# Mamba's small steps moved between ScalarE, VectorE and TensorE, and eight filler products in place of twelve at two layer norms

## The chip, the cores and the metric

The kernel runs one program on all 8 cores of one Trainium2 chip. The batch is split, 8 images to a core, and no core waits for another. The metric is the device time of the slowest core in microseconds (us). Below, PE is TensorE, DVE is VectorE, ACT is ScalarE, POOL is GpSimd, and SP is the queue of SyncE, from which all loads are issued.

## The reference, cut to what matters

A vision tower: a tokenizer with a deformable convolution, then Mamba, a routed feed-forward layer, rotary attention and experts, each on a layer norm of the sum so far. The change touches Mamba and the two layer norms that work on all tokens at once, ahead of Mamba and ahead of the routed layer.

```python
h = h + L0_attn(_layernorm(h))          # Mamba, below, forward and backward over an image
h = h + L0_ffn(_layernorm(h))           # routed layer
...
xz = h @ in_w.T;  u, z = jnp.split(xz, 2, axis=-1)
u = silu(conv_b + sum(conv_w[:, k] * up[:, k:k+Ls, :] for k in range(4)))
dbl = u @ xproj_w.T                     # 12 columns for dt, 16 for B, 16 for C
delta = jax.nn.softplus(dt @ dt_w.T + dt_b)
A = -jnp.exp(A_log)
hst = exp(delta * A) * hst + (delta * u) * B     # a scan over the positions, 16 states
y = sum over the states of (hst * C)
y = (y + u * Dp) * silu(z);  out = y @ out_w.T
```

## The kernel before

A core has 288 tokens: 8 images of 36 positions. Mamba's 384 channels are 3 tiles of 128 partitions (`DT`), and the 16 states in two directions make 32 units (`UNITS`). A unit `n` is one state of one direction, for all channels and tokens at once, 128 x 864 elements. It takes these steps, each on an engine of its own:

- ACT: `decays(n)`, three exponentials, which write the decay of the unit into `hs`. There are two buffers for it (`HS_RING`), so that unit n waits until unit n-2 has been used.
- POOL: `bu`, the input of the scan, from the product `du` of delta and u and a row of B. There are four buffers (`RING`).
- DVE: `scan(n)`, the recurrence itself, then for 22 of the units (`own`) the product with the row of C, `times_c(n)`. The other 10 units (`pooled`: 1, 4, 7 and so on) have that product made by POOL.
- PE: `total(n)` or `total_pooled(n)`, which adds the product into `ps_y` in PSUM.

The delta of the forward direction is a softplus in pieces: `absolute`, `exponential` and `logarithm` on ACT, then `softplus` and `times_u` on DVE, for each of the three tiles `k`. So that one scan can run over all images without a carry from one into the next, `starts_far` adds 1e30 to delta at each image's first position, and the decay there becomes zero. It comes after `times_u` and ahead of the decays.

Between the first units stand steps for the backward direction: the gates z (products `gates` on PE, `copy_gates` on ACT), the second convolution (`other_conv(k)` on PE, `copy_conv(k)` on ACT) with its SiLU, `xproj(1)` on PE, `rows(1)` on ACT and `dt_rows(1)` on DVE (both read what `xproj(1)` wrote), `dt_(1)` on PE, `other_parts` and `other_softplus` on ACT, `other_steps` on DVE, and `skips(1)` on PE. At which unit each stands in its engine's program is written out by hand, in lines such as `if n == 5:`. Every engine works through its program in order, so an instruction that waits holds up all that stand behind it. SP loads the rows of B and C for each unit into rings of eight.

Two functions of ScalarE that stand in different tables need a table load between them. SiLU has another table than the exponential and the logarithm (`EXP_LN`), and a copy, an absolute value and an addition go with any of them.

`layer_norm` computes statistics on DVE, a root on ACT, the scaled tokens on DVE, then turns them on PE into `ps_t`. While PE would have nothing to do it runs `warm_up`: products of the identity with itself into the same bank, ahead of `pe.wait_ge(normed, TILES)`, with the count as its last argument. PE makes two passes for each product of this type.

## Time and profile before

| what | us |
|---|---|
| median of 3 runs | 341.11 (340.86 to 341.36) |
| the profiled execution, its own time | 339.61 |
| its span on the slowest cores (4 and 5) | 338.3 |
| spans of the other cores | 334.5 to 337.4 |
| PE busy on core 5 | 283.3 (84%) |
| DVE busy | 232.7 (69%) |
| ACT busy | 158.2 (47%) |
| POOL busy | 108.0 (32%) |

The page is that of core 5. The busy shares are means over stages with different limits: between the first scan at 107.2 us and the end of the last C product at 200.4 us DVE has work nearly all the time and POOL not much less, while PE leads in the stages before and after. The row of the page with the granted clock of PE in 40 slices of 8.46 us has digits below 9 in several of the slices within Mamba:

```profile
PE   8897699796896959895665587997999889899997
DVE  0969996971447876999999984292635585559651
POOL 1000000000207985979999902530120370000000
PEclk9979979799996996787999999996999999999999
```

A slice is read by its place: slice 12 begins at 101.5 us, and slices 15 to 18 cover 126.9 to 160.7 us. Mamba's layer norm begins at about 84.7 us on this core, its first scan at 107.2 us, and the next layer norm at 207.05 us.

### The profile page before, as it was taken

Reading aid. Unit: us, or ns where it says so; the run is one execution under the profiler, and the core shown is the slowest. Engines: PE = TensorE matmul, PEld = TensorE weight load, DVE = VectorE, ACT = ScalarE, POOL = GpSimd, SP = SyncE. Lnnn points to the kernel's source line nnn. Section 1 sums busy time; section 2 is a strip of 40 time slices with the busy share of each in tenths; the row PEclk is TensorE's granted clock in tenths of the full one; section 3 lists DMA queues with packets and bytes.
Section 4 is the critical chain, followed back from the end, with each engine's and each line's share of the span. In section 5 each row is a group of like instructions: output and inputs, shape, how many; then the busy total and the mean of one; then the engine's idle time right before and its main releaser. Section 6 shows DMA issues by size and latency. Waiting matters only on the chain. (4 is left out here: it accounts for less than half of the span.)

```text
span 338.3 us, 4992 instructions; the slowest of 8 cores (334.5 to 338.3 us)
## 1 busy us (share of the span) xinstructions
PE 283.3 (84%) x1824; PEld 201.0 (59%) x1824; DVE 232.7 (69%) x401; ACT 158.2 (47%) x317; POOL 108.0 (32%) x80
## 2 busy tenths in 40 slices
PE   8897699796896959895665587997999889899997
PEld 7466578595764724452222246676878468677665
DVE  0969996971447876999999984292635585559651
ACT  2879965500465673744544442632253244443210
POOL 1000000000207985979999902530120370000000
PEclk9979979799996996787999999996999999999999
DMA  6866930000005993689798000000000000000000
GB/s 140 200 140 164 226 92 29 28 15 0 2 15 120 275 245 45 128 170 170 142 221 184 1 0 0 2 21 10 0 3 0 0 16 14 2 1 2 0 0 26
DMA packets 19367, 24.11 MB, mean 71 GB/s; under 512 B 6567, under 2 KB 16062, under 8 KB 19216
## 3 DMA queue, kind: packets, MB, share of 16 engines
q1 hardware_dynamic: 19344, 23.81, 31.7%
q8 instruction: 14, 0.23, 0.3%
q14 instruction: 9, 0.07, 0.1%
HBM read 23.00 MB, written 0.33 MB: 69 GB/s over the span
## 5 line engine op out<-in xcount | busy, mean ns | idle before, releaser
L1248 POOL TENSOR_TENSOR mb_bu<-mb_du,mb_b_row 128x864 f32<-128x864 f32 x31 | 61.5, 2011 | 1.9 <-DVE mb_du L1280 1.9
L1066 PE MATMUL mb_ps_y<-mb_prod,ident 128*128 128x512 f32 (+1 forms) x88 | 42.3, 611 | 22.7 <-DVE mb_prod L1305 22.7
L1297 DVE TENSOR_TENSOR_SCAN mb_hs<-mb_hs,mb_bu 128x864 f32<-128x864 f32 x22 | 42.9, 1949 | 3.2 <-ACT mb_hs L1179 3.1
L1066 PEld LDWEIGHTS mb_ps_y<-mb_prod,ident 128*128 128x128 f32 x88 | 16.8, 208 | 46.3 <-DVE mb_prod L1305 32.9
L431 PE MATMUL tok_ring<-tok_wts,tok_stem_pt 120*32 120x432 f32 (+1 forms) x240 | 37.4, 584 | 2.3 <-DVE tok_wts L667 2.3
L432 PE MATMUL tok_ring<-tok_wts,tok_stem_pt 120*32 120x144 f32 (+1 forms) x240 | 35.3, 307 | 0.0
L1179 ACT ACTIVATE mb_hs<-mb_free,mb_a_neg 128x288 f32<-128x288 f32 x48 | 20.1, 472 | 21.7 <-DVE mb_prod L1305 18.6
L432 PEld LDWEIGHTS tok_ring<-tok_wts,tok_stem_pt 120*32 120x32 f32 (+1 forms) x240 | 28.0, 118 | 3.5
L798 POOL TENSOR_TENSOR R<-R,mb_x 96x576 f32<-96x576 f32 x1 | 1.4, 1401 | 88.3 <-ACT mb_x L778 88.3
L1179 ACT ACTIVATE mb_hs<-mb_delta,mb_a_neg 128x288 f32<-128x288 f32 x48 | 21.5, 491 | 12.5 <-DVE mb_prod L1305 5.9
L667 DVE TENSOR_TENSOR tok_wts<-tok_wts,tok_coords_b 120x2880 f32<-120x2880 f32 (+3 forms) x12 | 25.9, 2158 | 0.4
L2101 PE MATMUL exp_ps<-ahead_eln_feat,w_exp_w 96*128 96x288 f32 x96 | 24.7, 411 | 0.2 <-DVE exp_hh L2252 0.2
L542 ACT ACTIVATE tok_wts<-tok_coords_b,tok_pix_xy 120x576 f32<-120x576 f32 x35 | 24.7, 769 | 0.0
L1305 DVE TENSOR_TENSOR mb_prod<-mb_hs,mb_c_row 128x864 f32<-128x864 f32 x22 | 23.3, 1057 | 0.8
L1234 POOL TENSOR_TENSOR mb_prod_p<-mb_kept,mb_c_row 128x864 f32<-128x864 f32 x10 | 20.1, 2006 | 5.2 <-DVE mb_kept L1297 5.1
L2101 PEld LDWEIGHTS exp_ps<-ahead_eln_feat,w_exp_w 96*128 96x128 f32 x96 | 17.8, 190 | 6.4 <-issue 1.2
L1297 DVE TENSOR_TENSOR_SCAN mb_kept<-mb_hs,mb_bu 128x864 f32<-128x864 f32 x10 | 19.5, 1947 | 1.8 <-ACT mb_hs L1179 1.8
L431 PEld LDWEIGHTS tok_ring<-tok_wts,tok_stem_pt 120*32 120x32 f32 (+1 forms) x240 | 16.0, 114 | 3.1 <-DVE tok_wts L667 3.1
L663 DVE TENSOR_SCALAR tok_wts<-tok_wts 120x2880 f32<-120x2880 f32 (+3 forms) x12 | 13.8, 1154 | 3.5 <-ACT tok_wts L542 3.5
L1066 PE MATMUL mb_ps_y<-mb_prod_p,ident 128*128 128x512 f32 (+1 forms) x40 | 16.1, 526 | 0.0
L2180 ACT ACTIVATE exp_h<-exp_ps,w_exp_b 128x288 f32<-128x288 f32 (+1 forms) x14 | 6.2, 497 | 16.9 <-PE exp_ps L2101 16.9
L549 ACT ACTIVATE tok_sampled<-tok_ring 128x432 f32<-128x432 f32 x8 | 4.2, 524 | 19.6 <-PE tok_ring L432 19.6
(409 smaller groups left out, 582.5 us busy)
## 6 DMA issues: line engine op xcount, KB each, us to landing
mb_c_row<-bc_scratch SPq DMA_DIRECT2D x31, 144.0 KB, 8.6
mb_b_row<-bc_scratch SPq DMA_DIRECT2D x30, 144.0 KB, 7.6
tok_coords_b<-offset_scratch SPq DMA_DIRECT2D x7, 540.0 KB, 8.0
w_exp_w<-in_e_w SPq DMA_DIRECT2D x6, 384.0 KB
tok_w_dcn<-in_dcn_w SPq DMA_DIRECT2D x1, 1152.0 KB, 8.1
w_mlp_w<-in_ffn_w SPq DMA_DIRECT2D x2, 576.0 KB
tok_patches<-in_patches SPq DMA_DIRECT2D x6, 168.0 KB, 4.2
w_inp_w<-in_in_w SPq DMA_DIRECT2D x1, 576.0 KB
```

The lines of the kernel that those rows point to most:

```text
L431: pe.matmul(out[c * QUAD:(c + 1) * QUAD, 0:MAIN], lhs, w[0:rows, k, 0:MAIN], start=k == 0, stop=k == KT - 1)
L432: last = pe.matmul(out[CHUNKS * QUAD:P, c * REST:(c + 1) * REST], lhs, w[0:rows, k, MAIN:SMP], start=False, stop=k == KT - 1 and c == CHUN ...
L542: last = act.activation(y.rearrange("p (h s) -> p h s", h=2) if n == 0 else y, src, ACT.Abs, bias=pix_xy[:, 1 + k:2 + k])
L663: dve.tensor_scalar(y[:, a:b, :], y[:, a:b, :], 1.0, 1.0, ALU.min, ALU.subtract).then_inc(haty_done, 1)
L667: dve.tensor_tensor(w, w, coords_b[:, n, 1, :].unsqueeze(1).to_broadcast([PT, b - a, SMP]), ALU.mult).then_inc(wts_done, 1)
L1066: last = pe.matmul(ps_y[:, at_cols], ident[:], flat(x)[:, at_cols], start=n == 0, stop=n == UNITS - 1)
L1179: last = act.activation(hs[n % HS_RING][:, k * TOK:(k + 1) * TOK], (delta, delta1)[d][:, k, :], ACT.Exp, scale=a_neg[:, k, s:s + 1])
L1234: pool.tensor_tensor(prod_p[i % 2][:], kept[i % 2][:], c_row[n % ROW_RING][:].unsqueeze(1).to_broadcast([P, DT, TOK]), ALU.mult).then_inc( ...
L1248: pool.tensor_tensor(bu[n % RING][:], du[d][:], b_row[n % ROW_RING][:].unsqueeze(1).to_broadcast([P, DT, TOK]), ALU.mult).then_inc(bu_done, 1)
L1297: dve.tensor_tensor_scan(o, a, x, 0.0, ALU.mult, ALU.add).then_inc(scan_done, 1)
L1305: dve.tensor_tensor(prod[i % 2][:], hs[n % HS_RING][:, 0:YCOLS].rearrange("p (k t) -> p k t", t=TOK), c_row[n % ROW_RING][:].unsqueeze(1). ...
L2101: last = pe.matmul(bank[g][0:rows(q), 0:TOK], lhs, featT[:, h, :], start=h == 0, stop=h == 1)
```

## The change

In Mamba:

1. `starts_far` goes from DVE to ACT. DVE's three instructions go; ACT gets three with the value from a small tile `far`, which POOL sets once, each right ahead of the first unit's decay of its tile.
2. ACT's chain for the forward delta is put in another order, with the table load ahead of `rows(0)`.
3. `copy_gates` stands behind the first unit's three decays, where it stood between the first and the second. The three `copy_conv` stand behind the decays of units 1, 2 and 3; they stood behind those of 1, 2 and 2.
4. The SiLU of the second convolution, with its two table loads, goes from unit 3 to unit 6; `xproj(1)` from unit 5 to 6, `dt_(1)` from 7 to 8, `skips(1)` from 9 to 11, `dt_rows(1)` from 6 to 8, `rows(1)` from 7 to 9, `other_parts` from 10 to 11, `other_softplus` from 11 to 12, and `other_steps` from 12 to 13.

In both calls of `layer_norm`, 8 fillers stand where 12 stood.

```diff
-            warm_up(pe, ps_t[0], ident, 12)
+            warm_up(pe, ps_t[0], ident, 8)
...
-                if n == 5:
+                if n == 6:
                     xproj(1)
-                if n == 7:
+                if n == 8:
                     dt_(1)
-                if n == 9:
+                if n == 11:
                     skips(1)
...
+            def starts_far(k):
+
+                act.wait_ge(du_done, k + 1)
+                starts = delta[:, k, 0:TOK:POS]
+                act.activation(starts, starts, ACT.Identity, bias=far[:]).then_inc(far_added, 1)
...
                 for k in range(DT):
+                    if n == 0:
+                        starts_far(k)
                     if d == 0:
-                        act.wait_ge(delta_done, min(k + 1 + (n == 0), DT))
-                    if n == 0 and k == 1:
-                        copy_gates()
+                        act.wait_ge(far_added, k + 1)
...
+            act.preload_act_table_set(EXP_LN)
             rows(0)
-            act.preload_act_table_set(EXP_LN)
...
                 decays(n)
-                if n == 1:
-                    copy_conv(0)
-                if n == 2:
-                    copy_conv(1)
-                    copy_conv(2)
-                if n == 3:
+                if n == 0:
+                    copy_gates()
+                if 1 <= n <= DT:
+                    copy_conv(n - 1)
+                if n == 6:
...
-            def starts_far(k):
-
-                dve.wait_ge(du_done, k + 1)
-                starts = delta[:, k, 0:TOK:POS]
-                dve.tensor_scalar(starts, starts, FAR, None, ALU.add).then_inc(delta_done, 1)
...
-                if n == 6:
+                if n == 8:
                     dt_rows(1)
-                if n == 12:
+                if n == 13:
                     other_steps()
```

ACT's program from the copy of the B and C rows (`mb_dbl`) to the last logarithm of the forward delta, before:

```order
L1142 ACTIVATE mb_dbl<-mb_hs 32x288
L1189 ACT_TABLE_LOAD
L1190 ACTIVATE w_scn_a_log<-w_scn_a_log 128x48
L1146 ACTIVATE mb_delta<-mb_hs 128x288 x2
L1150 ACTIVATE mb_delta<-mb_delta 128x288
L1146 ACTIVATE mb_delta<-mb_hs 128x288
L1150 ACTIVATE mb_delta<-mb_delta 128x288
L1154 ACTIVATE mb_delta<-mb_delta 128x288
L1150 ACTIVATE mb_delta<-mb_delta 128x288
L1154 ACTIVATE mb_delta<-mb_delta 128x288 x2
```

And the same place now:

```order
L1195 ACT_TABLE_LOAD
L1143 ACTIVATE mb_dbl<-mb_hs 32x288
L1197 ACTIVATE w_scn_a_log<-w_scn_a_log 128x48
L1147 ACTIVATE mb_delta<-mb_hs 128x288
L1151 ACTIVATE mb_delta<-mb_delta 128x288
L1147 ACTIVATE mb_delta<-mb_hs 128x288
L1155 ACTIVATE mb_delta<-mb_delta 128x288
L1151 ACTIVATE mb_delta<-mb_delta 128x288
L1147 ACTIVATE mb_delta<-mb_hs 128x288
L1155 ACTIVATE mb_delta<-mb_delta 128x288
L1151 ACTIVATE mb_delta<-mb_delta 128x288
L1155 ACTIVATE mb_delta<-mb_delta 128x288
```

The table load has gone ahead of the copy, and the first logarithm (L1154, now L1155) from sixth to fourth in the chain.

ACT's program from the first decay (L1179, written to `mb_hs`) to the second convolution's SiLU, before:

```order
L1179 ACTIVATE mb_hs<-mb_delta,mb_a_neg 128x288
L1133 ACTIVATE mb_z_gate<-mb_free 128x864
L1179 ACTIVATE mb_hs<-mb_delta,mb_a_neg 128x288 x5
L1137 ACTIVATE mb_u<-mb_free,w_scn_cols 128x288
L1179 ACTIVATE mb_hs<-mb_delta,mb_a_neg 128x288 x3
L1137 ACTIVATE mb_u<-mb_free,w_scn_cols 128x288 x2
L1179 ACTIVATE mb_hs<-mb_delta,mb_a_neg 128x288 x3
L1213 ACT_TABLE_LOAD
L1213 ACTIVATE mb_u<-mb_u 128x864
L1214 ACT_TABLE_LOAD
```

And now, from the last of the three far additions (`mb_far`):

```order
L1161 ACTIVATE mb_delta<-mb_delta,mb_far 128x8
L1186 ACTIVATE mb_hs<-mb_delta,mb_a_neg 128x288
L1134 ACTIVATE mb_z_gate<-mb_free 128x864
L1186 ACTIVATE mb_hs<-mb_delta,mb_a_neg 128x288 x3
L1138 ACTIVATE mb_u<-mb_free,w_scn_cols 128x288
L1186 ACTIVATE mb_hs<-mb_delta,mb_a_neg 128x288 x3
L1138 ACTIVATE mb_u<-mb_free,w_scn_cols 128x288
L1186 ACTIVATE mb_hs<-mb_delta,mb_a_neg 128x288 x3
L1138 ACTIVATE mb_u<-mb_free,w_scn_cols 128x288
L1186 ACTIVATE mb_hs<-mb_delta,mb_a_neg 128x288 x9
L1220 ACT_TABLE_LOAD
L1220 ACTIVATE mb_u<-mb_u 128x864
```

The far addition is new here, the gates' copy (`mb_z_gate`) has gone behind the third decay, each convolution copy (`mb_u`) has a unit's decays behind it, and nine more decays stand ahead of the table load.

PE's program at units 5 to 7, where `mb_prod` and `mb_prod_p` are the totals, `w_scn_w_x` is `xproj(1)` and `w_scn_w_dt` the start of `dt_(1)`, before:

```order
L1066 MATMUL mb_ps_y<-mb_prod,ident 128x512
L1066 MATMUL mb_ps_y<-mb_prod,ident 128x352
L1013 MATMUL mb_free<-mb_u,w_scn_w_x 64x288 x3
L1066 MATMUL mb_ps_y<-mb_prod,ident 128x512
L1066 MATMUL mb_ps_y<-mb_prod,ident 128x352
L1066 MATMUL mb_ps_y<-mb_prod_p,ident 128x512
L1066 MATMUL mb_ps_y<-mb_prod_p,ident 128x352
L1030 MATMUL mb_free<-mb_dbl,w_scn_w_dt 128x288
L1030 MATMUL mb_free<-mb_dbl,w_scn_w_dt 128x224
```

And now:

```order
L1067 MATMUL mb_ps_y<-mb_prod,ident 128x512
L1067 MATMUL mb_ps_y<-mb_prod,ident 128x352
L1067 MATMUL mb_ps_y<-mb_prod,ident 128x512
L1067 MATMUL mb_ps_y<-mb_prod,ident 128x352
L1014 MATMUL mb_free<-mb_u,w_scn_w_x 64x288 x3
L1067 MATMUL mb_ps_y<-mb_prod_p,ident 128x512
L1067 MATMUL mb_ps_y<-mb_prod_p,ident 128x352
L1067 MATMUL mb_ps_y<-mb_prod,ident 128x512
L1067 MATMUL mb_ps_y<-mb_prod,ident 128x352
L1031 MATMUL mb_free<-mb_dbl,w_scn_w_dt 128x288
```

`xproj(1)` has gone behind one more total.

## Rows read from the trace of the kernel before

**Rows 1.** The cores: span, and mean granted clock.

```profile
core 1: 334.7 us, clock 0.957
...
core 5: 338.3 us, clock 0.939
core 6: 337.4 us, clock 0.944
```

**Rows 2.** DVE of core 5 in time: start, us, instruction, [idle before <-releaser].

```profile
101.71 0.46 DVE L1262 SCALAR_TENSOR_TENSOR mb_delta<-mb_hs,mb_delta 128x288 f32<-128x288 f32 x1 [0.75 <-ACT mb_delta L1154]
...
107.22 1.97 DVE L1297 TENSOR_TENSOR_SCAN mb_hs<-mb_hs,mb_bu 128x864 f32<-128x864 f32 x1 [1.77 <-ACT mb_hs L1179]
...
116.62 1.97 DVE L1297 TENSOR_TENSOR_SCAN mb_hs<-mb_hs,mb_bu 128x864 f32<-128x864 f32 x1 [1.28 <-ACT mb_hs L1179]
...
121.52 1.96 DVE L1297 TENSOR_TENSOR_SCAN mb_kept<-mb_hs,mb_bu 128x864 f32<-128x864 f32 x1 [1.84 <-ACT mb_hs L1179]
...
132.53 0.45 DVE L1258 COPY mb_dbl<-mb_free 12x288 f32<-12x288 f32 x1 [3.15 <-PE mb_free L1013]
...
201.76 1.31 DVE L1356 TENSOR_TENSOR mb_y<-mb_ps_y,mb_z_gate 128x288 f32<-128x288 f32 x3 [1.32 <-PE mb_ps_y L1066]
```

**Rows 3.** ACT of core 5 in time.

```profile
97.69 0.40 ACT L1142 ACTIVATE mb_dbl<-mb_hs 32x288 f32<-32x288 f32 x1 [1.10 <-PE mb_hs L1013]
98.11 1.28 ACT L1189 ACT_TABLE_LOAD   x1
99.40 0.24 ACT L1190 ACTIVATE w_scn_a_log<-w_scn_a_log 128x48 f32<-128x48 f32 x1
...
104.98 0.51 ACT L1179 ACTIVATE mb_hs<-mb_delta,mb_a_neg 128x288 f32<-128x288 f32 x1 [2.31 <-DVE mb_delta L1273]
105.48 0.89 ACT L1133 ACTIVATE mb_z_gate<-mb_free 128x864 f32<-128x864 f32 x1
```

**Rows 4.** PE of core 5 in time.

```profile
98.53 0.40 PE L1026 MATMUL mb_hs<-mb_dbl,w_scn_w_dt 13*128 13x288 f32 x1
...
106.43 8.38 PE L1004 MATMUL mb_free<-mb_u_pre,diag_taps 128*128 128x288 f32 x24 [3.11 <-ACT mb_z_gate L1133]
```

**Rows 5.** Stretches of core 5: us; busy PE, PEld, DVE, ACT, POOL; PEclk; DMA.

```profile
84.70:87.70 3.00, 2.85 (x25) 2.66 (x25) 2.54 (x13) 0.21 (x1) 0.00 (x0) 1.00 0.02 5
103.40:106.40 3.00, 0.00 (x0) 0.00 (x0) 2.02 (x6) 1.42 (x3) 2.06 (x4) 0.72 0.33 107
...
126.00:131.00 5.00, 4.52 (x7) 1.93 (x8) 3.35 (x3) 1.35 (x3) 5.00 (x3) 0.50 0.80 121
```

**Rows 6.** A stretch of core 6, with the first norm's fillers.

```profile
86.40:90.90 4.50, 4.46 (x26) 4.49 (x27) 2.54 (x13) 0.21 (x1) 0.00 (x0) 0.62 0.01 4
```

**Rows 7.** A stretch of core 6, with its second convolution's first part.

```profile
109.80:113.80 4.00, 4.00 (x9) 3.02 (x10) 3.17 (x3) 2.03 (x5) 4.00 (x3) 0.50 0.96 168
```

**Rows 8.** DVE of core 6 in time.

```profile
115.65 1.97 DVE L1297 TENSOR_TENSOR_SCAN mb_hs<-mb_hs,mb_bu 128x864 f32<-128x864 f32 x1
...
119.53 1.97 DVE L1297 TENSOR_TENSOR_SCAN mb_hs<-mb_hs,mb_bu 128x864 f32<-128x864 f32 x1 [0.82 <-ACT mb_hs L1179]
...
132.74 0.45 DVE L1258 COPY mb_dbl<-mb_free 12x288 f32<-12x288 f32 x1 [0.45 <-PE mb_free L1013]
```

**Rows 9.** DVE of core 1 in time.

```profile
118.95 1.96 DVE L1297 TENSOR_TENSOR_SCAN mb_kept<-mb_hs,mb_bu 128x864 f32<-128x864 f32 x1 [0.94 <-ACT mb_hs L1179]
...
128.90 0.45 DVE L1258 COPY mb_dbl<-mb_free 12x288 f32<-12x288 f32 x1 [2.09 <-PE mb_free L1013]
```

**Rows 10.** The page, parts 5 and 6: busy, mean ns; KB and us to landing.

```profile
L1248 POOL TENSOR_TENSOR mb_bu<-mb_du,mb_b_row 128x864 f32<-128x864 f32 x31 | 61.5, 2011 | 1.9 <-DVE mb_du L1280 1.9
...
L1297 DVE TENSOR_TENSOR_SCAN mb_hs<-mb_hs,mb_bu 128x864 f32<-128x864 f32 x22 | 42.9, 1949 | 3.2 <-ACT mb_hs L1179 3.1
...
L1305 DVE TENSOR_TENSOR mb_prod<-mb_hs,mb_c_row 128x864 f32<-128x864 f32 x22 | 23.3, 1057 | 0.8
...
mb_c_row<-bc_scratch SPq DMA_DIRECT2D x31, 144.0 KB, 8.6
```

More of the change, by code:

```diff
@@ L888, in mamba @@
         diag, skip_diag = diags.taps, diags.skip
+        far = m.sb("far", [P, 1])
         a_neg = m.sb("a_neg", [P, DT, N_STATE])
@@ L907, in mamba @@
         own = [n for n in range(UNITS) if n not in pooled]
-        a_exp, a_done, ones_set = m.sems("a_exp a_done ones_set")
+        a_exp, a_done, ones_set, far_set, far_added = m.sems("a_exp a_done ones_set far_set far_added")
         u_mm, conv_mm, silu_done, item_mm, item_copied, z_done, tap_done = m.sems(
@@ L1168, in decays @@
                 if d == 1:
-                    act.wait_ge(delta_done, DIR1)
+                    act.wait_ge(delta_done, 1)
                 if n - HS_RING in pooled:
@@ L1187, in _ @@
                 silu(k)
+            act.preload_act_table_set(EXP_LN)
             rows(0)
-            act.preload_act_table_set(EXP_LN)
             act.activation(a_log[:], a_log[:], ACT.Exp).then_inc(a_exp, 1)
             absolute(0)
+            exponential(0)
             absolute(1)
-            exponential(0)
+            logarithm(0)
+            exponential(1)
             absolute(2)
-            exponential(1)
-            logarithm(0)
+            logarithm(1)
             exponential(2)
-            logarithm(1)
             logarithm(2)
             act.wait_ge(a_done, 1)
+            act.wait_ge(far_set, 1)
             for n in range(UNITS):
@@ L1214, in _ @@
                     act.preload_act_table_set(EXP_LN)
-                if n == 7:
+                if n == 9:
                     rows(1)
-                if n == 10:
+                if n == 11:
                     other_parts()
-                if n == 11:
+                if n == 12:
                     other_softplus()
@@ L1226, in _ @@
                 pool.memset(dbl[d][0:B_ROW, :], 1.0).then_inc(ones_set, 1)
+            pool.memset(far[:], FAR).then_inc(far_set, 1)
             def times_c(n):
@@ L1331, in _ @@
                 dve.tensor_copy(row[:], bank).then_inc(row_copied, 1)
-            softplus(0)
-            times_u(0)
-            softplus(1)
-            starts_far(0)
-            times_u(1)
-            softplus(2)
-            starts_far(1)
-            times_u(2)
-            starts_far(2)
+            for k in range(DT):
+                softplus(k)
+                times_u(k)
             for n in range(UNITS):
```

## The prediction, made before the changed kernel ran

> **What bounds the kernel now.** Begin with the cores: they don't wait for each other, the time is the slowest one's, and core 6 lies only 0.9 us under core 5 while core 1 lies 3.6 us under it [rows 1]. Then read DVE in time on core 5. From the first scan on it has the next instruction ready nearly always, so Mamba lasts as long as DVE's work plus DVE's waits, and a wait removed there is time removed if no other takes its place. There are four such waits: 1.77 us ahead of the first scan, 1.28 and 1.84 for a decay at units 3 and 4, and 3.15 for the products of `xproj(1)` [rows 2]. Then ACT and PE in time tell who was late in each of them [rows 3, 4]. Last come the stretches with the granted clock: PE stood still for 3 us before the second convolution, and the clock fell there [rows 5]. A result within 0.2% of the median (0.7 us) counts as no change below.
>
> **The start of the scans.** ACT's chain for the forward delta could not begin before its table was loaded: the copy of the rows at 97.69, then the load to 99.39, then the small exponential at 99.40 [rows 3]. The copy had waited 1.10 us [rows 3], and the 1.28 us load now lies mostly in that wait: it ends about 0.2 us after the copy could have begun. PE's first delta product ends at 98.53 + 0.40 = 98.93 [rows 4], so the first `absolute` starts near 99.0 where it stood behind the small exponential at 99.40 + 0.27 = 99.67, a step of 0.7. The first logarithm is fourth in the chain and not sixth, which with steps of a third of a microsecond and one dependent step of 0.45 makes it end at 100.5; it ended just before 101.71, where DVE had waited 0.75 us for it [rows 2]. DVE's three pairs (`softplus`, `times_u`, 0.46 us each as in [rows 2]) follow the logarithms with no far addition between them, and the last is done near 103.3. ACT then has three far additions, each taken as 0.24 us like the 128x48 exponential [rows 3] (a 128x8 tile is less work, a value from memory perhaps more, so 0.2 to 0.5 each), and three decays at 0.5. The last addition waits for 103.3, so the third decay ends at 104.4, and the gates' copy of 0.89 us [rows 3] is behind it and no longer ahead. POOL's three small products end at 104.2 by the same distance from `times_u`. The first scan starts at 104.45, not at 107.22 [rows 2]: **2.8 us less**, between 2.0 with the dear additions and 3.1.
>
> Here the Trainium skill speaks against the change. The trace has the table load at 1.28 us and the next activation 0.01 us after it [rows 3]. The Trainium skill ("ScalarE: Activation LUTs", What ACT_TABLE_LOAD costs) gives about 1283 ns for the load and about 1380 ns more for a drain, 2.66 us for every switch. By that rule the load would end 1.4 us later than I have it, and 1.4 of the 2.8 us would be lost; the trace shows no such drain, and I go by the trace.
>
> **The waits behind it.** Two convolution copies no longer stand together, and the SiLU with its two loads (2 x 1.28 + 0.93, the load as in [rows 3]) no longer stands between two decays that DVE wants at once. At unit 6 it follows the pooled unit 4, when ACT is a unit ahead. Counted forward with DVE's pace of some 2.96 us for an own unit (a scan of 1.95 and a product of 1.06 [rows 10], which overlap by 0.05) and 1.87 for a pooled one, the decay of unit 7 is late by 0.4 us. That stands in place of 1.28 and 1.84. The wait of 3.15 us was for PE at half clock (0.50 in that stretch [rows 5]), with `xproj(1)` and its copy after neighbouring units. Eight passes of about 280 columns took 4.0 us at that clock [rows 7], so 0.5 each, and 0.25 at the full one: a total (1728 columns) 1.5 us and the six passes of `xproj(1)` 1.5. Both now start behind unit 6's product, and the copy on DVE stands behind units 7 and 8, 4.8 us later, which covers 3.0. The 3.15 us go whole; with the clock down 6.0 us stand against 4.8, and some 1 us is left. `other_steps` one unit later still leaves POOL two units for its first backward product, and costs nothing.
>
> What is late next is the first convolution's copy. It now stands ahead of unit 2's decays, and that convolution starts when the gates' copy ends: at 105.2 and not 106.43 [rows 4]. If the clock falls as before, at about 104.7 (0.72 over the stretch [rows 5]), eight passes take until 108.7, the decays end at 110.5, and DVE, free at 109.3, waits 1.2 us. With the clock up it waits nothing. Behind it DVE needs C rows, which take 8.6 us to land [rows 10]. The first eight are loaded as early as before and wanted 2 to 7 us sooner. No wait of before was for a row, but how near one came these rows don't say: 0 to 1 us, and I take 0.
>
> Sum for core 5: 2.8 + (0.1 + 1.28 + 1.84 + 3.15 - 1.2 - 0.4) = **7.5 us** less. The 0.1 is a small gap before unit 2.
>
> **The other cores decide.** Core 1 kept its clock and had waits of 0.94 and 2.09 only [rows 9]: 2.8 + 3.0 - 0.4 = 5.4. Core 6 had its clock at 0.50 in the convolutions, the whole of the first one taking 4 us [rows 7]. There PE is late with the gates themselves, so the first convolution starts no sooner, and unit 2 can be scanned at 115.65 as before [rows 8]: the 2.8 us are lost in a wait at units 1 and 2. Only what comes after is won: 0.82, about 1.85 as on core 5, and 0.45 [rows 8], less 0.4: 2.7. So without the fillers core 5 goes to 330.8, core 1 to 329.3, and core 6 to 337.4 - 2.7 = 334.7, the slowest. The slowest core gains 3.6 us.
>
> **The fillers.** With the clock up, 24 passes take 2.85 us [rows 5], about what DVE needs for the norm, so transposes wait for DVE and fewer fillers save nothing. On core 6 the clock was down for most of them, and they filled the 4.5 us [rows 6]. There the transposes waited for fillers, and a third fewer saves up to 1.5 us. Against it PE now rests 0.9 us more, twice. The trace of before doesn't show what that does, so both ends: nothing, or a clock that is lower through the 4 us ahead of it, at half speed 2 us lost, at either norm. The nearest row for a rest that cost the clock is 3 us long [rows 5]. I take -1.4 for core 6 at the first norm and +1.4 at the second for a fall on some core, since with eight cores one will have it: together 0.
>
> The Trainium skill ("TensorE: Matmul & The Clock Gate", Part 1) has the throttled state as the default which activity releases, and the trace agrees in kind: 0.72 over the 3 us of rest and 1.00 over the fillers of core 5 [rows 5]. By that rule alone every cut filler is a risk and none a gain.
>
> So the profiled execution would go from 339.61 us (1.3 over its span of 338.3) to some 336.0. The median of the runs lies 1.5 above that execution; those runs had slow phases more often, as on cores 4 and 5, which gain most, so I take 0.9 us more for them: 341.1 - 4.5 = **336.6 us**.
>
> **Rivals.**
> A, the forecast: 336.6, its own range 335.0 to 338.6.
> B, the full gain: the slowest core has the short wait for the convolution, and both norms keep their clock. For it: cores 4 and 5 were the slowest and gain 7.5. Against it: core 6 is close. 341.1 - 7 = 334.1.
> C, less gain: PE's clock is low behind the first norm on a core that also has the slow convolution. The 12 passes of the in-projection at 0.5 and not 0.25 are 3 us: 339.6. For it: core 6 had slow fillers there already [rows 6], and fewer products now stand before the transposes. Against it: it saves 1.5 us at the same place.
> D, slower: the same fall, but lasting through all of PE's work from the first norm to `xproj(0)`, 34 passes with in-projection, convolution and `xproj(0)`, 8.5 us at full speed and 17 at half. It decides from the point where the loss on the slowest core passes its 3.6 us gain. Price: 8.5 less 1.5 less 3.6 is about 3.4, so 344.5. For it: the clock stayed at 0.50 over 4 us of unbroken convolution [rows 7]. Against it: no core shows it low for 17 us.
> E, the change doesn't do what it says: DMA or POOL takes DVE's place. POOL's products of 2.01 us x31 [rows 10] and ten more of the same leave it 82 us against DVE's 87, so it may cost 1 us at most: 337.6, inside A's range.
>
> F, the moved table load keeps ACT longer than its 1.28 us, by the 1.4 us of the drain named above: 338.0, inside A's range too. Against it stands the 0.01 us gap in [rows 3].
>
> **How the numbers follow.** A 0.55 (E in it with 0.04, F with 0.02), B 0.18, C 0.17, D 0.06, and 0.04 for gains and losses that cancel within 0.2%. Faster: A, B and nearly all of C, 0.89; same 0.04; slower 0.07. The range leaves out D and a little of B and C: 333.4 to 339.8, and A's own stands above.
>
> **What would show it.** First scan 6.8 us after `dt_rows(0)`, not 9.5. Waits of DVE: none for PE ahead of `dt_rows(1)`, under 0.6 before unit 7, 0 or 1.2 or about 3 before unit 2 according to the clock. The stretch from the first C product on unchanged at 7.8 us for three units. Transposes at both norms waiting for DVE on every core. Wrong would be: an extra gap behind the earlier table load; DVE waiting for C rows; a granted clock of 0.5 during the in-projection or the qkv products of the slowest core.

## The result, and the profile after

The changed kernel took 336.43 us (median of 4 runs, 334.92 to 336.84), and the kernel before 340.99 us in the same comparison: a ratio of 0.9858, with a 95% interval of 0.9825 to 0.9892. The forecast was 336.6. In some executions of every kernel, the one before too, the cores of one die show a lower clock from start to end and take some per cent longer: the ratios and the means of cores below leave such executions and dies out, the medians don't (four of e4's six runs are such). The profiled execution took 334.92 us, and its slowest core is now core 6. Its span and mean granted clock:

```profile
core 6: 333.6 us, clock 0.944
```

The page of core 6, the busy times, the clock in 40 slices, and the lines that answer to [rows 10]:

```profile
PE 280.9 (84%) x1808; PEld 200.4 (60%) x1808; DVE 232.4 (70%) x398; ACT 159.3 (48%) x320; POOL 108.0 (32%) x81
...
PEclk9979979999797999996999997896799999999999
...
L1256 POOL TENSOR_TENSOR mb_bu<-mb_du,mb_b_row 128x864 f32<-128x864 f32 x31 | 61.6, 2016 | 3.0 <-DVE mb_du L1282 3.0
...
L1299 DVE TENSOR_TENSOR_SCAN mb_hs<-mb_hs,mb_bu 128x864 f32<-128x864 f32 x22 | 42.9, 1949 | 2.3 <-ACT mb_hs L1186 2.3
...
L1307 DVE TENSOR_TENSOR mb_prod<-mb_hs,mb_c_row 128x864 f32<-128x864 f32 x22 | 23.3, 1057 | 0.8
```

DVE and ACT do as much as before, and PE, with fewer fillers, 2.4 us less. The wait for decays ahead of scans has gone from 3.2 us on one core to 2.3, but the page is one of another core, and with the clock at another place. So read the cores in time. DVE of core 6, the rows that answer to [rows 2, 8]:

```profile
97.18 0.45 DVE L1266 COPY mb_dbl<-mb_hs 12x288 f32<-12x288 f32 x1 [2.85 <-PE mb_hs L1014]
...
101.47 0.75 DVE L1275 TENSOR_TENSOR mb_du<-mb_delta,mb_u 128x288 f32<-128x288 f32 x1
...
102.62 0.78 DVE L1275 TENSOR_TENSOR mb_du<-mb_delta,mb_u 128x288 f32<-128x288 f32 x1
104.38 1.97 DVE L1299 TENSOR_TENSOR_SCAN mb_hs<-mb_hs,mb_bu 128x864 f32<-128x864 f32 x1 [0.97 <-ACT mb_hs L1186]
...
110.64 1.97 DVE L1299 TENSOR_TENSOR_SCAN mb_hs<-mb_hs,mb_bu 128x864 f32<-128x864 f32 x1 [1.34 <-ACT mb_hs L1186]
...
124.84 1.96 DVE L1299 TENSOR_TENSOR_SCAN mb_kept<-mb_hs,mb_bu 128x864 f32<-128x864 f32 x1 [0.41 <-ACT mb_hs L1186]
...
129.66 0.43 DVE L1266 COPY mb_dbl<-mb_free 12x288 f32<-12x288 f32 x1
...
194.04 1.32 DVE L1352 TENSOR_TENSOR mb_y<-mb_ps_y,mb_z_gate 128x288 f32<-128x288 f32 x3 [1.32 <-PE mb_ps_y L1067]
...
208.29 1.12 DVE L1420 TENSOR_TENSOR fat_kb<-ffn_ps,w_msk_k 96x432 f32<-96x432 f32 x2 [4.34 <-PE ffn_ps L1641]
212.45 0.45 DVE L1662 COPY ffn_q<-ffn_ps 96x288 f32<-96x288 f32 x1 [3.04 <-PE ffn_ps L1641]
```

Cut at `dt_rows(0)` (97.18), the first scan (104.38) and `mb_y` (194.04), and set beside core 5 of before, which was the slowest there (97.69, 107.22 and 201.76 [rows 2], span 338.3):

| us | before, core 5 | after, core 6 |
|---|---|---|
| start to `dt_rows(0)` | 97.7 | 97.2 |
| to the first scan | 9.5 | 7.2 |
| to `mb_y` | 94.5 | 89.7 |
| to the end | 136.5 | 139.6 |
| sum | 338.3 | 333.6 |

Mamba gave 7.2 us, and the part behind it took 3.1 back. The waits of DVE for `ffn_ps` show where: 4.34 and 3.04 us. On cores 1, 3 and 5 the same two are 2.37 and 1.72, as on every core before; on core 0 of the changed kernel they are 3.81 and 1.96, a fall for a part of the stretch, worth 1.7 us. PE and the clock of core 6 (PE in time; then stretches, with the columns of [rows 5]):

```profile
99.50 3.41 PE L1047 MATMUL mb_free<-mb_feat,w_inp_w 96*128 96x288 f32 x16
...
202.55 0.70 PE L789 MATMUL fln_ps_t<-ident,fln_x 96*96 96x96 f32 x6 [1.24 <-DVE fln_x L751]
204.05 1.24 PE L1641 MATMUL ffn_ps<-ffn_norm,w_qkv_w 97*96 97x288 f32 x2 [0.79 <-ACT ffn_norm L771]
```

```profile
203.80:209.90 6.10, 5.85 (x13) 3.52 (x14) 1.27 (x3) 2.90 (x5) 3.06 (x4) 0.51 0.00 0
228.00:236.00 8.00, 8.00 (x28) 6.65 (x28) 2.08 (x8) 1.97 (x5) 0.00 (x0) 0.50 0.01 2
```

The qkv products ran at the lower of the clock's two levels, 1.2 GHz, and cost (4.34 - 2.37) + (3.04 - 1.72) = 3.3 us. The second stretch, at 228 us, is a fall of another kind. The kernel before has it too, in whole or in part on all eight cores; of the changed kernel's eight, cores 3, 6 and 7 have it. On core 5 of before:

```profile
232.00:236.00 4.00, 4.00 (x35) 3.36 (x31) 1.18 (x4) 0.69 (x4) 0.00 (x0) 0.50 0.02 4
```

Without any fall the part from `mb_y` to the end takes 133.1 to 133.6 us; each whole fall adds about 3.3. Before there was one (136.5), on core 6 now there are two (139.6). The one at 228 us is called the late fall below.

### The profile page after: what moved, and what is told of

The parts are those of the page before. It is cut to its first block and busy times, and to the rows that moved or that the text cites. A ratio compares the mean times of both kernels' runs of the same rounds, so it can differ in the third digit from the quotient of the medians.

```text
span 333.6 us, 4960 instructions; the slowest of 8 cores (327.9 to 333.6 us)
## 1 busy us (share of the span) xinstructions
PE 280.9 (84%) x1808; PEld 200.4 (60%) x1808; DVE 232.4 (70%) x398; ACT 159.3 (48%) x320; POOL 108.0 (32%) x81
## 5 line engine op out<-in xcount | busy, mean ns | idle before, releaser
L1256 POOL TENSOR_TENSOR mb_bu<-mb_du,mb_b_row 128x864 f32<-128x864 f32 x31 | 61.6, 2016 | 3.0 <-DVE mb_du L1282 3.0
L1067 PE MATMUL mb_ps_y<-mb_prod,ident 128*128 128x512 f32 (+1 forms) x88 | 38.9, 567 | 21.7 <-DVE mb_prod L1307 21.7
L1067 PEld LDWEIGHTS mb_ps_y<-mb_prod,ident 128*128 128x128 f32 x88 | 15.7, 195 | 43.1 <-DVE mb_prod L1307 31.4
L431 PE MATMUL tok_ring<-tok_wts,tok_stem_pt 120*32 120x432 f32 (+1 forms) x240 | 35.8, 562 | 2.4 <-DVE tok_wts L667 2.4
L432 PE MATMUL tok_ring<-tok_wts,tok_stem_pt 120*32 120x144 f32 (+1 forms) x240 | 33.7, 298 | 0.0
L432 PEld LDWEIGHTS tok_ring<-tok_wts,tok_stem_pt 120*32 120x32 f32 (+1 forms) x240 | 27.2, 115 | 3.0
L1307 DVE TENSOR_TENSOR mb_prod<-mb_hs,mb_c_row 128x864 f32<-128x864 f32 x22 | 23.3, 1057 | 0.8
L431 PEld LDWEIGHTS tok_ring<-tok_wts,tok_stem_pt 120*32 120x32 f32 (+1 forms) x240 | 15.4, 112 | 3.2 <-DVE tok_wts L667 3.2
L1067 PE MATMUL mb_ps_y<-mb_prod_p,ident 128*128 128x512 f32 (+1 forms) x40 | 17.3, 557 | 0.0
L468 PE MATMUL tok_ps_dcn<-tok_w_dcn,tok_sampled 128*96 128x192 f32 x72 | 12.3, 328 | 0.7 <-ACT tok_sampled L549 0.7
```

The costliest lines, as they stand in the source:

```text
L431: pe.matmul(out[c * QUAD:(c + 1) * QUAD, 0:MAIN], lhs, w[0:rows, k, 0:MAIN], start=k == 0, stop=k == KT - 1)
L432: last = pe.matmul(out[CHUNKS * QUAD:P, c * REST:(c + 1) * REST], lhs, w[0:rows, k, MAIN:SMP], start=False, stop=k == KT - 1 and c == CHUN ...
L1067: last = pe.matmul(ps_y[:, at_cols], ident[:], flat(x)[:, at_cols], start=n == 0, stop=n == UNITS - 1)
L1256: pool.tensor_tensor(bu[n % RING][:], du[d][:], b_row[n % ROW_RING][:].unsqueeze(1).to_broadcast([P, DT, TOK]), ALU.mult).then_inc(bu_done, 1)
L1307: dve.tensor_tensor(prod[i % 2][:], hs[n % HS_RING][:, 0:YCOLS].rearrange("p (k t) -> p k t", t=TOK), c_row[n % ROW_RING][:].unsqueeze(1). ...
```

## The experiments

The time of a run is that of its slowest core, and which core that is hangs on where the clock falls. So beside each ratio I give a second number: the mean span of the cores, over all runs of a kernel, on dies where no core had a mean clock under 0.90. It rests on 28 to 128 cores that scatter by 1.6 to 2.8 us, and differences of half a microsecond mean little. Three chips gave 337.7, 337.7 and 338.1 for the kernel before, so kernels of different chips can be compared by it. The ratios can't be so well: on the chip of e9, e11 and e12 the kernel before had a median of 345.6 us, against 342.2 and 341.4 on the chips of e1 to e4 and of e5 to e7, so ratios from there look better than they are. The last two columns are means over the cores of the profiled execution alone (six of them for e2 and e9). "8 + 12" is 8 fillers at the first norm and 12 at the second.

| kernel | mean of cores | ratio to before (95%) | `dt_rows(0)` to `mb_y` | `mb_y` to the end |
|---|---|---|---|---|
| the kernel before | 337.7; 337.7; 338.1 | | 102.0 | 136.3 |
| the changed kernel, 8 + 8 | 331.6; again (e5) 331.2 | 0.9858; 0.9832 (0.9759 to 0.9905) | 96.9; 96.1 | 136.3; 135.6 |
| e1: 8 + 12 | 329.5 | 0.9755 (0.9692 to 0.9818) | 96.5 | 135.1 |
| e2: 12 + 12 | 330.7 | 0.9776 (0.9707 to 0.9844) | 97.7 | 134.5 |
| e3: kernel before, 8 + 8 | 338.1 | 0.9972 (0.9934 to 1.001) | 103.2 | 136.7 |
| e4: e1, copies one unit later | 328.9 | 0.9755 (0.9664 to 0.9847) | 96.0 | 135.0 |
| e6: e4, weights later | 328.8 | 0.974 (0.968 to 0.9799) | 96.0 | 134.7 |
| e7: start part alone, 12 + 12 | 336.2 | 0.9986 (0.9948 to 1.0024) | 102.4 | 135.1 |
| e9: unit moves alone, 12 + 12 | 331.7 | 0.9816 (0.971 to 0.9922) | 97.8 | 134.5 |
| e11: e6, last convolution later | 328.1 | 0.964 (0.9568 to 0.9713) | 95.5 | 135.0 |
| e12: e11 with 5 + 12 | 331.6 | 0.9798 (0.973 to 0.9866) | 95.4 | 134.8 |

e8 and e10 were run once each, for their profiles (341.20 and 335.14 us).

**e1, twelve fillers at the second norm.**

```diff
-            warm_up(pe, ps_t[0], ident, 8)
+            warm_up(pe, ps_t[0], ident, {"mln": 8, "fln": 12}[tag])
```

> The changed kernel with 12 fillers again at the second norm alone, 8 at the first. Theory A (the cut at the second norm costs: with 8 fillers PE rests longer ahead of the transposes, and the granted clock falls to 0.5 in the qkv products on most cores): the fall at 203 to 211 us goes on every core, DVE's waits for ffn_ps go from 4.3 and 3.0 us back to about 2.4 and 1.7 on cores 2, 4, 6 and 7, and the time falls by about 3 us, from 336.4 to about 333.4. Rival (the fall at the second norm belongs to the earlier end of Mamba or to chance, not to the fillers): the fall stays on some cores, waits of 4 us stay, and the time is within 1 us of 336.4.

Median 333.93 us. No core has the fall. DVE of core 0, and the transposes on PE of core 6, with 0.36 us of rest ahead of them where the changed kernel has 1.24:

```profile
205.93 1.12 DVE L1420 TENSOR_TENSOR fat_kb<-ffn_ps,w_msk_k 96x432 f32<-96x432 f32 x2 [2.37 <-PE ffn_ps L1641]
208.77 0.45 DVE L1662 COPY ffn_q<-ffn_ps 96x288 f32<-96x288 f32 x1 [1.72 <-PE ffn_ps L1641]
```

```profile
201.83 0.70 PE L789 MATMUL fln_ps_t<-ident,fln_x 96*96 96x96 f32 x6 [0.36 <-DVE fln_x L751]
```

Theory A held: 8 fillers at the second norm cost 2 us in the mean of the cores, and 2.5 in the median, where I had 3.

**e2, twelve at both: Mamba's moves alone.** The diff is the count 12 in place of 8 at both.

> Mamba's moves alone, with 12 fillers at both norms. Theory A (8 at the first norm save about 0.9 us on cores whose clock is low there, 12 at the second keep the clock): 0.5 to 1 us slower than the kernel with 8 and 12, so about 334.2, and still about 2 us faster than the changed kernel. DVE's wait for the first norm's transposes is 2.2 us again on the cold cores. Rival 1 (fillers do nothing at either norm): 336.4. Rival 2 (8 at the first norm lose more later, by a low clock from the in-projection on): faster than the kernel with 8 and 12, below 333.

Median 334.93 us, and the mean 1.2 above e1. The direction is that of theory A, but the gain of the 8 at the first norm is larger than the transposes show. DVE of core 2 in time, and PE's gates there:

```profile
90.14 0.57 DVE L758 TENSOR_SCALAR mb_feat<-mln_ps_t,w_mln_gb 96x288 f32<-96x288 f32 x1 [2.24 <-PE mln_ps_t L789]
...
114.08 1.97 DVE L1299 TENSOR_TENSOR_SCAN mb_hs<-mb_hs,mb_bu 128x864 f32<-128x864 f32 x1 [2.63 <-ACT mb_hs L1186]
```

```profile
101.65 5.60 PE L1047 MATMUL mb_free<-mb_feat,w_inp_w 96*128 96x288 f32 x16
```

The transposes come 0.9 us later than with 8 fillers (2.24 against 1.36). Over the in-projection the clock is 1.00 with either count, but over the gates it is at 0.59 on this core, and they take 5.60 us. The wait before unit 2 is 2.62 to 2.65 us on cores 2, 4 and 5. On core 6 of the changed kernel the clock stays at 1.00 over the gates, which take 3.41 us there as on all its cores, and the wait is 1.34. The two stretches, core 2 of e2 and core 6 of the changed kernel:

```profile
101.65:107.25 5.60, 5.59 (x17) 4.05 (x16) 4.48 (x9) 4.47 (x13) 3.21 (x4) 0.59 0.54 44
...
99.50:102.91 3.41, 3.41 (x17) 2.63 (x16) 3.27 (x8) 3.31 (x11) 1.41 (x2) 1.00 0.58 34
```

So on such a core fewer fillers save 0.9 us at the norm and 1.3 more in Mamba.

**e3, the filler cut alone.** `warm_up(pe, ps_t[0], ident, 8)` in the kernel before.

> The kernel before with 8 fillers at both norms and nothing else changed. Theory A: the first norm gives up to 0.9 us, the second costs about 3 us on the cores where the clock falls, so slower than before by 2 us, about 343. Rival (the fillers do not matter, or matter only together with Mamba's moves): 341, same as before, with no fall of the clock in the qkv products.

Median 341.29 us against 342.19, a ratio that can't be told from 1. Theory A missed. On none of the eight profiled cores did the clock fall in the qkv products; all have 2.37 and 1.72. PE rests 1.24 us ahead of the transposes there too, as long as in the changed kernel, so that rest alone doesn't bring the fall: the cut is harmful only together with Mamba's moves. In the mean the first norm's cut gave nothing here either (338.1 against 337.7).

**e5, the changed kernel once more**, beside e6 to e8 on their chip.

> The changed kernel itself once more, on the chip of the other runs of this call: 8 fillers at both norms. Theory A (with Mamba's moves, 8 fillers at the second norm let the clock fall in the qkv products on about half of the cores): DVE waits of 4.3 and 3.0 us for ffn_ps on at least three cores, and a mean of the undisturbed cores near 331.5, 2 us above that of 12 fillers there. Rival (the difference between 336.4 and 333.9 was one of chips): no such fall, a mean of the cores near 329.5.

Median 336.46 us, mean 331.2, against 329.5 in e1. The fall is there on six of eight cores, on four of them only in part (3.8 and 1.9 us); waits of 4.3 and 3.0 came on two cores, where I had at least three. The cores of both profiles sort themselves: eleven cores had less than 89.7 us from the first scan to `mb_y`, and all eleven fell, five of them in part; five had 90.0 us or more, and none did; nor did the eight cores of e3, with 90.9 or more. With 12 fillers at the second norm no core waited more than 2.8 us at the first of the two places, however short Mamba was. Why a shorter Mamba brings the fall stays open.

**e4, the convolution copies one unit later**, on e1.

```diff
-                if 1 <= n <= DT:
-                    copy_conv(n - 1)
+                if 2 <= n <= DT + 1:
+                    copy_conv(n - 2)
```

> 8 and 12 fillers, and each convolution copy stands one unit later on ScalarE: behind the decays of units 2, 3 and 4, not 1, 2 and 3. Theory A (the wait of 1.3 us before unit 2 comes from the first copy, which waits for the convolution and holds up unit 2's decays): the wait before unit 2 goes on cores 2, 4, 6 and 7 and 1, 3, the last C product ends 1.2 us earlier there, and the time falls by about 1.2 us against the kernel with 8 and 12 fillers, to about 332.2. Rival (the decays of unit 2 are late for another reason, or the time comes back as a wait for C rows by DMA, as core 5 of the changed kernel had with 2.1 us): a wait of the same size turns up at unit 2, 5 or 6, and the time stays within 0.4 us.

The ratio is that of e1, but it rests on two runs (334.16 and 334.53 us; the median of all six is 339.8), and the mean is 0.6 us below e1's, where I had 1.2. The trace says more: on six cores the wait before unit 2 is gone and Mamba takes 88.2 us from the first scan, where e1 has 88.2 only on two cores and 89.5 to 90.0 on six. On cores 0 and 1 the rival came, and Mamba took 90.3 and 90.6. DVE of core 0:

```profile
121.75 1.06 DVE L1307 TENSOR_TENSOR mb_prod<-mb_hs,mb_c_row 128x864 f32<-128x864 f32 x1 [1.41 <-DMA mb_c_row<-bc_scratch]
...
125.66 1.06 DVE L1307 TENSOR_TENSOR mb_prod<-mb_hs,mb_c_row 128x864 f32<-128x864 f32 x1 [0.98 <-DVE mb_hs L1299]
```

These are waits for C rows: the first is named so, and for the second the scan that is named had ended 0.98 us before, so that only the row was left.

**e6, the weights later**, on e4: `LATE_FROM = 10`, where it was 6, so that SP's first load of 576 KB for a later stage stands behind the rows of unit 10.

> 8 and 12 fillers, convolution copies one unit later, and SP's loads of later weights from unit 10 on and not from unit 6 (LATE_FROM). Theory A (C rows were late because the weights' loads, up to 576 KB each, went between them): no wait of DVE for a C row on any core, Mamba 88.2 us from the first scan to mb_y on all eight cores, where it was 88.2 on six and 90.3 and 90.6 on two; time about 332.5 to 333. Rival (the rows are slow by themselves, as broadcast to 128 partitions from one place): waits of 0.7 to 2.1 us at units 3 to 6 on one or more cores stay.

Median 332.81 us. No core waits for a C row, nor does any in e11 and e12, which keep this edit: none of 24. In the eight profiles with the unit moves and the weights from unit 6 (the changed kernel, e1, e2, e4, e5, e8, e9, e10) 6 cores of 64 did. That speaks for theory A, and isn't proof, since four of those eight profiles had no such core either. What theory A didn't expect are waits of 1.4 to 1.7 us at unit 3 on cores 3, 5 and 6. DVE and PE of core 3:

```profile
115.45 1.06 DVE L1307 TENSOR_TENSOR mb_prod<-mb_hs,mb_c_row 128x864 f32<-128x864 f32 x1 [1.69 <-PE mb_ps_y L1067]
```

```profile
105.57 8.29 PE L1005 MATMUL mb_free<-mb_u_pre,diag_taps 128*128 128x288 f32 x24 [0.98 <-ACT mb_z_gate L1134]
```

24 products of the second convolution took 8.29 us at a low clock (0.70 over them), and `total(0)` behind them, at 113.70 us, freed DVE's product buffer too late.

**e7, the start part alone**, 12 + 12: far additions on ACT, the new order of its chain with the table load first, gates' copy behind the third decay; all else at its old unit.

> Only the start of the scans is changed against the kernel before (far additions on ScalarE, the table load first, the gates' copy behind the third decay); copies, SiLU, xproj(1) and what follows stand at their old units, with 12 fillers. Theory A (the two parts are independent): first scan 7.2 us after dt_rows(0) as in the changed kernel, but waits of 1.84 us at unit 4 and 2 to 3.2 us before dt_rows(1) again; with a low clock at the first convolution part of the gained 2.3 us comes back as a longer wait at unit 1 or 2. About 1.5 to 2.3 us faster than before on each core. Rival (moving the start alone exposes nothing new and gives all, or exposes all): 2.3 on every core, or nothing.

Ratio 0.9986: nothing in the time, and 1.5 us in the mean of the cores. The first scan comes 7.2 us after `dt_rows(0)` on all cores, 2.3 us sooner, but from `dt_rows(0)` to `mb_y` the profiled cores take 102.4 us in the mean, against 102.0 before. So the rival's second half, nothing, is what came in Mamba; what the profile has less is behind `mb_y`, where three of the eight cores lack the late fall. DVE of core 2 shows how the start is given back:

```profile
111.19 1.97 DVE L1302 TENSOR_TENSOR_SCAN mb_hs<-mb_hs,mb_bu 128x864 f32<-128x864 f32 x1 [2.56 <-ACT mb_hs L1186]
...
115.37 1.97 DVE L1302 TENSOR_TENSOR_SCAN mb_hs<-mb_hs,mb_bu 128x864 f32<-128x864 f32 x1 [1.12 <-ACT mb_hs L1186]
...
131.20 0.45 DVE L1269 COPY mb_dbl<-mb_free 12x288 f32<-12x288 f32 x1 [3.07 <-PE mb_free L1014]
```

2.56 us at unit 2 and 1.12 at unit 3, where the kernel before waited 1.28 at unit 3 [rows 2]: 2.4 us more, for the 2.3 that were gained. Then comes the old wait for PE, 3.07. The one of 1.84 at unit 4 is there too.

**e9, the unit moves alone**, 12 + 12, with the old start.

> The other part alone, against the kernel before: copies behind units 1, 2 and 3, SiLU at unit 6, xproj(1) at 6 and what follows, with the old start of the scans and 12 fillers. Theory A (the start's 2.3 us pay only together with these moves, since PE's convolution and the SiLU are what Mamba runs into next): first scan 9.5 us after dt_rows(0), the waits of 1.84 and 2.1 to 3.2 us are gone, mb_y 88.2 to 88.6 us after the first scan on cores with the clock up where it was 90.9 to 94.5, mean of the undisturbed cores 4 to 4.5 us below before, of which start alone gave 1.5 and both gave 7. Rival (the unit moves carry everything): a mean 6 to 7 below before, 334.5 or less for the slowest core.

The mean is 6.4 below before; I had 4 to 4.5, and the rival's number came. But from `dt_rows(0)` to `mb_y` the cores take 97.8 us, 4.2 below before, which is the size that I gave these moves. Some 1.8 us more lie behind `mb_y`, where none of the six cores has the late fall, and no theory here had that. DVE of core 4 takes 88.2 us from the first scan to `mb_y`, and the only wait between them at these units is that of unit 7:

```profile
125.57 1.96 DVE L1294 TENSOR_TENSOR_SCAN mb_kept<-mb_hs,mb_bu 128x864 f32<-128x864 f32 x1 [0.41 <-ACT mb_hs L1179]
```

Both parts give 7.0 (e2), so of the start's 2.3 us some 0.6 came through in the means of cores, and 0.1 by the profiles (97.7 and 97.8 from `dt_rows(0)` to `mb_y`). It depends on the clock: core 0 of the changed kernel, with its clock up, takes 95.4 us there, 2.3 less than core 0 of e9, and on cores whose clock falls in the second convolution more than half of it goes back into the wait before unit 2.

**e8, POOL's first products later**, on e1.

```diff
             for k in range(DT):
-                pool.wait_ge(du_done, k + 1)
+                pool.wait_ge(du_done, DT)
```

> 8 and 12 fillers; POOL's three small products for unit 0 begin only when all three tiles of du are there, so that none runs beside DVE's times_u. Theory A (times_u of tiles 1 and 2 took 0.75 and 0.78 us and not 0.46 because it waited for POOL's product, whose end it always followed by 0.3 us): both take 0.46, the third du is ready about 0.6 us earlier, and the first scan starts about 0.6 us later all the same, since the three products now follow one another. Rival (times_u waits for ACT or for the softplus just ahead of it): they still take 0.75 us.

```profile
102.15 0.46 DVE L1275 TENSOR_TENSOR mb_du<-mb_delta,mb_u 128x288 f32<-128x288 f32 x1
...
103.01 0.46 DVE L1275 TENSOR_TENSOR mb_du<-mb_delta,mb_u 128x288 f32<-128x288 f32 x1
106.01 1.97 DVE L1299 TENSOR_TENSOR_SCAN mb_hs<-mb_hs,mb_bu 128x864 f32<-128x864 f32 x1 [2.54 <-POOL mb_bu L1248]
```

`times_u` takes 0.46 us for each tile again, on all cores and here on DVE of core 0, and the first scan starts 8.1 us after `dt_rows(0)`, 0.95 later (I had 0.6). In the changed kernel two of DVE's three took 0.75 and 0.78 (above), beside these products of POOL on core 6:

```profile
101.11 0.79 POOL L1248 TENSOR_TENSOR mb_bu<-mb_du,mb_b_row 128x288 f32<-128x288 f32 x1 [9.64 <-DVE mb_du L1275]
102.30 0.79 POOL L1248 TENSOR_TENSOR mb_bu<-mb_du,mb_b_row 128x288 f32<-128x288 f32 x1 [0.39 <-DVE mb_du L1275]
```

101.11 + 0.79 = 101.90, and `times_u` ended at 102.22; 102.30 + 0.79 = 103.09, and the next ended at 103.40. Each ended 0.3 us behind POOL's product, which had started before it.

**e10, the table load back behind the rows' copy**, on e1.

```diff
-            act.preload_act_table_set(EXP_LN)
             rows(0)
+            act.preload_act_table_set(EXP_LN)
```

> 8 and 12 fillers; the table load stands again behind the copy of the rows, and ahead of the small exponential. Theory A (the load of 1.28 us is worth only the place that it has: in the 1.1 us wait it is hidden, behind the copy it is not; nothing follows it): the load starts 0.4 us after PE's xproj rows and ends 1.1 to 1.3 us later than in the changed kernel, the first absolute starts about 0.7 us later, and the first scan comes 0.6 to 0.8 us later, 7.9 us after dt_rows(0); the instruction behind the load starts at most 0.03 us after its end. Rival (a drain of 1.4 us follows every load and was hidden in some wait): a gap of more than 1 us behind the load.

The first scan comes 7.9 us after `dt_rows(0)` on all eight cores, 0.7 later, as theory A has it. ACT of core 3:

```profile
98.16 1.28 ACT L1196 ACT_TABLE_LOAD   x1
99.46 0.24 ACT L1197 ACTIVATE w_scn_a_log<-w_scn_a_log 128x48 f32<-128x48 f32 x1
```

98.16 + 1.28 = 99.44, and the next starts at 99.46.

**e11, the last part of the convolution later**, on e6.

```diff
-            for k in range(DT):
+            for k in range(DT - 1):
                 other_conv(k)
...
                 if n == 0:
+                    other_conv(DT - 1)
+                if n == 3:
                     skips(0)
```

> As e6, and on TensorE the third part of the second convolution stands behind total(0), skips(0) behind total(3). Theory A (with a low clock total(0) came late behind 24 products of the convolution, so that DVE waited 1.4 to 1.7 us for a product buffer at unit 3): these waits go, Mamba takes 88.2 us from the first scan to mb_y on all eight cores whatever the clock, and the mean of the undisturbed cores falls by about 0.6 us to 328.2, the median to about 332.3. Rival (PE is late by its whole work there, so the wait moves to unit 5 or 6): waits of over 1 us at a later unit on a core with a low clock.

Median **331.17 us**, mean 328.1, ratio 0.964: faster than both kernels, with the lowest median and mean here, though e6 and e4 are within 0.8 us in the mean. Mamba takes 88.2 to 88.5 us from the first scan on all cores, and 95.4 to 95.7 from `dt_rows(0)`: the start's 2.3 us have now come through on every core, also with a low clock. All that DVE of core 3, one with a low clock there, still waits for decays:

```profile
117.26 1.97 DVE L1301 TENSOR_TENSOR_SCAN mb_hs<-mb_hs,mb_bu 128x864 f32<-128x864 f32 x1 [0.41 <-ACT mb_hs L1188]
...
123.43 1.96 DVE L1301 TENSOR_TENSOR_SCAN mb_kept<-mb_hs,mb_bu 128x864 f32<-128x864 f32 x1 [0.15 <-ACT mb_hs L1188]
```

**e12, five fillers at the first norm**, on e11.

> As e11 with 5 fillers at the first norm in place of 8. Theory A (on cores with a low clock the fillers still hold up the transposes: DVE waits 1.36 us for them where warm cores wait 0.87): the wait is 0.87 on all cores, 0.5 us less on half of them, mean of the cores 0.2 us lower. Rival (fewer fillers let the clock fall or stay low in the in-projection and convolution): a granted clock of 0.5 in the in-projection on some cores, and a later dt_rows(0) by 2 us or more there.

Median 336.42 us, the mean 3.5 above e11. The rival held: DVE waits 1.36 us for the transposes on every core, and `dt_rows(0)` starts at 101.2 in the mean of the profiled cores, at 98.2 in e11. What is left of that wait is not the fillers: PE itself waits for DVE ahead of the transposes there (1.63 us on core 6), and the six transposes take 1.19 us at the low clock, 0.70 with the clock up. A stretch of core 3 with the in-projection, of e12 and then of e11:

```profile
94.00:96.00 2.00, 2.00 (x5) 1.39 (x5) 0.46 (x1) 0.00 (x0) 1.43 (x4) 0.50 0.00 0
```

```profile
88.00:90.00 2.00, 1.56 (x7) 1.27 (x8) 0.58 (x2) 1.41 (x4) 0.51 (x1) 1.00 0.03 8
```

With 5 fillers the clock was at its lower level in the in-projection (0.50), with 8 at its upper one (1.00), and over the whole in-projection it was 0.51 to 0.57 on all eight cores of e12 and 1.00 on all eight of e11. Five is too few here, and eight enough.

## Why the forecast held, and where it did not

**The start of the scans: 2.8 forecast, 2.3 measured** (7.2 us, not 6.8, on every core). ACT of core 6:

```profile
96.10 1.28 ACT L1195 ACT_TABLE_LOAD   x1
97.40 0.40 ACT L1143 ACTIVATE mb_dbl<-mb_hs 32x288 f32<-32x288 f32 x1
...
101.66 0.30 ACT L1161 ACTIVATE mb_delta<-mb_delta,mb_far 128x8 f32<-128x8 f32 x1
...
108.86 0.50 ACT L1138 ACTIVATE mb_u<-mb_free,w_scn_cols 128x288 f32<-128x288 f32 x1 [2.53 <-PE mb_free L1005]
109.26 1.34 ACT L1186 ACTIVATE mb_hs<-mb_delta,mb_a_neg 128x288 f32<-128x288 f32 x3
```

The convolution's first copy waits 2.53 us for PE there (108.86), and unit 2's decays stand behind it (109.26), which makes the 1.34 us before unit 2. At the start the failed term is "DVE's three pairs, 0.46 us each": two of the six instructions waited for POOL, 0.6 us together (e8). The far addition took 0.30, not 0.24. The Trainium skill ("SBUF — State Buffer", SBUF: two separate sides) describes the port pair that the two engines share as an exclusive lock: between a VectorE instruction with two SBUF inputs and a GpSimd one that reads SBUF, the one that starts first has it to its end, and the other waits. For `times_u` the trace agrees: POOL's product had started first both times, and `times_u` ended 0.3 us after it. For the products with C rows, also of two SBUF inputs, it doesn't: 22 of them took 1057 ns each beside POOL's 2016 ns products. The measurement decides: the wait is there beside the three small products, and not beside the large ones.

**The table load: as forecast.** Its end and the next start lie 0.02 us apart (96.10 + 1.28, then 97.40), and e10 shows that the place is worth 0.7 us. The 1.38 us of drain that the Trainium skill ("ScalarE: Activation LUTs", What ACT_TABLE_LOAD costs) adds to a load shows in neither, so rival F is out.

**The waits: right in kind and size, but for one case.** There is none for PE ahead of `dt_rows(1)` on any core of the changed kernel (129.66 above), against 3.15 [rows 2]; 0.41 before unit 7, forecast as 0.4, in place of 1.28 and 1.84. Three units without a wait take 7.8 us (110.64 to 118.44). Before unit 2 the forecast had 0, 1.2 or about 3 us by the clock: it was 0 on cores 0 and 5, 1.2 to 1.34 on cores 2, 4, 6 and 7, and 2.62 to 2.65 in e2 with the clock low in the gates. On cores 1 and 3 it was 1.70, a case that I had not counted. The sums from `dt_rows(0)` to `mb_y` came near for each case: 95.4 us with the clock up (core 1 of before less 5.4 is 95.1), 96.7 to 97.2 with it low in the second convolution and no late row (core 5 less 7.5 is 96.6; the forecast's terms for it add up to 7.57), and 98.2 in e2 with it low in the gates too (core 6 less 2.7 is 98.5).

**"Core 6 decides" failed.** I gave a core with a low clock 2.7 us, and so took 3.6 for the slowest core. With 12 fillers that would have been near: core 2 of e2 takes 98.15 us from `dt_rows(0)` to `mb_y`, core 6 of before 101.2, a gain of 3.1. But with 8 the clock stayed up through the gates and fell only for the second convolution, and core 6 gained 4.4 us. I had counted the fillers and Mamba apart, where the first decide the clock in the second.

**C rows: taken as 0, in a range of 0 to 1.** Core 5, with no wait before unit 2, had 2.5 us of such waits and took 1.9 longer than core 0. DVE in time:

```profile
122.36 1.06 DVE L1307 TENSOR_TENSOR mb_prod<-mb_hs,mb_c_row 128x864 f32<-128x864 f32 x1 [2.12 <-issue]
...
125.67 1.06 DVE L1307 TENSOR_TENSOR mb_prod<-mb_hs,mb_c_row 128x864 f32<-128x864 f32 x1 [0.39 <-DVE mb_hs L1299]
```

The first is put down to nothing that the profile shows (`issue`); the scan that it needs and the totals on PE had ended over a microsecond before, so only the row is left. Rival E was real on cores 1 and 5, on core 5 beyond the 1 us that I allowed, but cost the slowest core nothing.

**The fillers: 0 forecast as -1.4 and +1.4.** By e2 and e1, the first cut gives 1.2 us in the mean, and as much from `dt_rows(0)` to `mb_y` (97.7 and 96.5); by e1, e5 and the changed kernel, the second costs 1.7 to 2.1 in the mean, and on a core 1.7 us where the clock falls in part and 3.3 where it falls whole. That term, "+1.4 at the second for a fall on some core", was less than half of the whole fall that the slowest core had, and a fall came on most cores. It stands at the place which the forecast named as what would be wrong: a granted clock of 0.5 in the qkv products of the slowest core.

**The late fall: a term that the forecast doesn't have.** In the mean of the cores Mamba's moves gave 7.0 us (e2), but in the profiles only 4.3 of them lie between `dt_rows(0)` and `mb_y` (102.0 and 97.7). Another 1.8 lie behind `mb_y` (136.3 and 134.5), in stages that no edit touched: all eight cores of before and of e3 have the late fall in whole or part, two of six in e2 and none of six in e9. Why the clock falls there less often stays open.

So 336.6 was met by errors that cancel, and that it was met to 0.2 us is luck. In the mean of the cores Mamba's moves gave 7.0 us, the late fall in them, the first norm 1.2 and the second took 1.9: 6.3 together, which is 337.7 less 331.4. On core 6, where I had 2.7 for Mamba, -1.4 and +1.4, they were 4.4, -0.9 and +3.3. And its span went from 337.4 to 333.6 with two more terms that nothing here explains: beyond the 0.9, it came to Mamba 2.7 us sooner still, and beyond the 3.3 it has 0.8 more behind it. The full gain of rival B is what e1 and e2 come near to (333.9 and 334.9). C's mechanism, a low clock in the in-projection, did not occur with 8 fillers (1.00 on all cores of the changed kernel) and did with 5 (e12).
